# Turning the scores of the last batch but one a unit earlier, its first square root two units later, and a shorter last result

## The edit

Four things change, all in the last two batches' tails.

- The first root of batch 6 and its norm: ScalarE takes the root at k = 11 where it was k = 9, VectorE the norm at k = 10 where it was 9.
- TensorE turns the normalized tokens and the scores of batch 6 at k = 26 where it was 27, and makes `processed` at 29 where it was 30.
- One more step of filler behind the linear output of batch 7 (12 for 11).
- The last result: GpSimd makes x + xn and gelu - xn (it was x + xn and x + gelu). VectorE makes (gelu - xn) * keep0 + (x + xn). ScalarE's four products (x + xn) * keep1, and the mask keep1 for batch 7, are gone.

```diff
             pool.wait_ge(S["gel"], B)
-            nc.gpsimd.tensor_tensor(spare(4), last, gel_of(B - 1), ALU.add).then_inc(S["both_ways"], 1)
+            nc.gpsimd.tensor_tensor(spare(4), gel_of(B - 1), xn_of(B - 1), ALU.subtract).then_inc(S["both_ways"], 1)
...
-                    if k == at(t, 11):
+                    if k == 11:
                         if t == 0:
                             act.wait_ge(S["in_tail"], 16 * len(tail_loads))
                         root_t(t, 0)
...
-            def others():
-                act.wait_ge(S["both_ways"], 1)
-                act.wait_ge(S["keep"], 1)
-                for c in range(NC):
-                    nc.scalar.activation(spare(5)[:, c, :], spare(3)[:, c, :], ACT.Copy, scale=keep[:, 1, c:c + 1]).then_inc(S["others"], 1)
...
-            others()
...
-                    if t == LATE and k == 30:
+                    if t == LATE and k == 29:
                         processed(t)
...
                         linear_output(t)
-                        idle(t, 11)
-                    if k == at(t, 29):
+                        idle(t, 12)
+                    if k == (26 if t == LATE else 29):
                         turn_t(t, 1)
...
-                ins = V.tensor_scalar(keep[:, 1, :], place_t[:, :], float(KEEP), None, ALU.is_ge)
-                if t == B - 1:
-                    ins.then_inc(S["keep"], 1)
+                if t < B - 1:
+                    V.tensor_scalar(keep[:, 1, :], place_t[:, :], float(KEEP), None, ALU.is_ge)
                 lr(t, V.tensor_scalar(keep[:, 0, :], place_t[:, :], float(KEEP), None, ALU.is_lt))
...
                 for c in range(NC):
-                    dve.wait_ge(S["others"], c + 1)
-                    ins = V.scalar_tensor_tensor(res_of(B - 1)[:, c, :], spare(4)[:, c, :], keep[:, 0, c:c + 1], spare(5)[:, c, :], ALU.mult, ALU.add)
+                    ins = V.scalar_tensor_tensor(res_of(B - 1)[:, c, :], spare(4)[:, c, :], keep[:, 0, c:c + 1], spare(3)[:, c, :], ALU.mult, ALU.add)
...
-                    if k == at(t, 11):
+                    if k == (10 if t == LATE else 11):
                         tail_norm(t, 0)
```

More of the change, by code:

```diff
@@ L836, in build_rest @@
         fa = psum("fa", [P, T])
-        names = """w2s both_ways keep others none lo chain_l eps_dec in_x in_b2 in_rest_x in_last_x in_front in_tail ones2 w1s chain_f chain_t
+        names = """w2s both_ways none lo chain_l eps_dec in_x in_b2 in_rest_x in_last_x in_front in_tail ones2 w1s chain_f chain_t
                  stats_f mv_f std_f rstd_f xn_f turn_f xT_f logits exp rw rwT_ps rwT rwd rb xs z hr y ye ya yT_ps
```

## The computation

```python
x = x + attention(layernorm(x))        # 16 heads, weights 1/(eps + distance)^2
x = x + experts(layernorm(x))          # 8 experts of width 512, top 2 of 8 by softmax
x = x + linear_attention(layernorm(x)) # relu features with decay, 16 heads
x = x + token_ffn(layernorm(x))

def token_ffn(xn):                     # per batch of 512 tokens here
    scores = xn @ w_router
    top = top_k(scores, 384)
    return xn.at[top].set(gelu(xn[top] @ w_block))
```

## The kernel as it stood

| | before |
|---|---|
| time, median of 3 runs | 1422.97 us |
| profiled execution, its own time | 1423.09 us |
| its span | 1421.3 us |
| TensorE (PE) busy | 1388.2 us (98%) |
| VectorE (DVE) busy | 1091.0 us (77%) |
| ScalarE (ACT) busy | 1100.7 us (77%) |
| GpSimd (POOL) busy | 840.3 us (59%) |
| chain that ended last | PE 86%, DVE 8%, ACT 5% |

### One profiled run, no edit

How to read it: one execution, slowest core, us unless ns; L and a number is a source line. 1 busy time by engine, 2 the same in 40 slices (tenths; PEclk the granted TensorE clock), 3 DMA queues, 4 the chain that set the end, 5 groups by cost and what they waited for, 6 DMA issues and landing times.

```text
span 1421.3 us, 18230 instructions
## 1 busy us (share of the span) xinstructions
PE 1388.2 (98%) x6486; PEld 743.3 (52%) x6486; DVE 1091.0 (77%) x2046; ACT 1100.7 (77%) x951; POOL 840.3 (59%) x657
## 2 busy tenths in 40 slices
PE   8999999999999999999999999899999999999996
PEld 5444444444443444444444444445777777777675
DVE  7887887888888887887888778635677686776857
ACT  2799889979978979979979979944676776776752
POOL 4568777778778778868877876411333433333330
PEclk9999999999999999999999999999999999999999
DMA  3000110101101101101101012442011010110100
GB/s 113 1 17 17 24 46 17 23 25 38 24 17 46 24 17 33 37 17 31 39 16 32 16 30 61 115 142 106 1 68 60 8 68 1 68 60 8 68 1 15
DMA packets 45705, 54.99 MB, mean 39 GB/s; under 512 B 13808, under 2 KB 32368, under 8 KB 44464
## 3 DMA queue, kind: packets, MB, share of 16 engines
q1 hardware_dynamic: 45616, 53.84, 12.6%
HBM read 48.97 MB, written 4.85 MB: 38 GB/s over the span
## 4 chain that ended last, share of the span: by engine, by line
PE 86%; DVE 8%; ACT 5%; issue 1%; DMA 0%; DVEq 0%; SPq 0%; ACTq 0%
PE sc L406 14%; PE av L419 13%; PE z L74 12%; PE pj L74 12%; PE y L1221 8%; PE sc L401 6%; PE y L74 5%; PE pj L383 4%; PE pj L451 4%; DVE w L597 3%; PE pj L429 2%; ACT w L684 1%; ACT w L688 1%; ACT w L680 1%; DVE high L565 1%
## 5 line engine op out<-in xcount | busy, mean ns | idle before, releaser
L597 DVE TENSOR_SCALAR w<-sc 128x1024 f32<-128x1024 f32 x256 | 301.2, 1217 | 70.0 <-PE sc L406 68.9
L680 ACT ACTIVATE w<-w 128x2048 f32<-128x2048 f32 x128 | 237.5, 1904 | 123.6 <-DVE w L597 123.2
L320 POOL TENSOR_TENSOR wsum<-wsum,w 128x512 f32<-128x512 f32 x248 | 317.9, 1282 | 19.4
L969 POOL TENSOR_TENSOR hr_l<-hr,hr_h 128x512 fp32r<-128x512 f32 x112 | 151.9, 1356 | 263.1 <-ACT hr L1025 263.1
L406 PE MATMUL sc<-query,key 64*128 64x512 f32 x1024 | 243.1, 594 | 0.0
L684 ACT ACTIVATE w<-w 128x2048 f32<-128x2048 f32 x128 | 240.1, 1899 | 0.4
L688 ACT ACTIVATE w<-w 128x2048 f32<-128x2048 f32 x128 | 239.8, 1897 | 0.0
L419 PE MATMUL av<-w,vt 128*64 128x512 f32 x1024 | 233.8, 598 | 2.6 <-ACT w L688 2.5
L1025 ACT ACTIVATE hr<-z,b 128x512 f32<-128x512 f32 x256 | 173.4, 684 | 67.7 <-PE z L74 67.6
L306 POOL TENSOR_TENSOR sqq<-query 128x512 f32<-128x512 f32 x63 | 65.6, 1042 | 187.6 <-DVE query L537 147.4
L317 POOL TENSOR_TENSOR wsum<-w 128x512 f32<-128x512 f32 x124 | 159.4, 1285 | 5.2 <-ACT w L688 5.2
(11 more groups left out here) (215 smaller groups left out, 2362.5 us busy)
## 6 DMA issues: line engine op xcount, KB each, us to landing
hT<-head_recips SPq DMA_DIRECT2D x64, 256.0 KB, 3.9
rb<-routing SPq DMA_DIRECT2D x8, 2048.0 KB, 6.9
w<-in_W SPq DMA_DIRECT2D x16, 256.0 KB, 4.8
xa<-in_X SPq DMA_DIRECT2D x8, 256.0 KB, 4.5
xc<-in_X SPq DMA_DIRECT2D x8, 256.0 KB, 2.7
x<-xc SPq DMA_DIRECT2D x8, 256.0 KB, 3.9
x<-x SPq DMA_DIRECT2D x1, 1792.0 KB, 7.9
out<-prod SPq DMA_DIRECT2D x7, 256.0 KB, 2.3
```

The lines of the kernel that those rows point to most:

```text
L320: nc.gpsimd.tensor_tensor(wsum[:, u, :], wsum[:, u, :], w[:, j % 2, u, c, :], ALU.add).then_inc(s_added, 1)
L597: nc.vector.tensor_scalar(w[:, s, 2 * r:2 * r + 2, c, :], sc[:, i, :, :], 0.0, None, ALU.max).then_inc(s_d2, 1)
L680: nc.scalar.activation(w[:, j % 2, u, :, :], w[:, j % 2, u, :, :], ACT.Sqrt).then_inc(s_sqrt, 1)
```

## Forecast, written ahead of the run

All three places were taken to lie on the chain that ended last, so gains add: 1.24 + 0.85 + 0.60 = 2.69 us off 1422.97 us gives 1420.3 us, range 1418.7 to 1422.2 us.

## Measured

The kernel needs nearly the same time, 0.21% less.

| | before | after |
|---|---|---|
| median of 20 runs each | 1422.2 us (1420.4 to 1423.73) | 1419.58 us (1417.42 to 1421.31) |
| ratio after / before | | 0.9979, 95% interval 0.9973 to 0.9986 |
| span of the profiled execution | 1421.3 us | 1416.1 us |
| TensorE busy | 1388.2 us | 1385.1 us |

The kernel became faster: by 2.62 us between the medians (0.18%), and by 0.21% by the ratio, whose interval means 2.0 to 3.8 us. The two profiled spans lie 5.2 us apart, twice that, and the first thing to find in the traces is which part of the 5.2 us belongs to the change.

The account below looks back on a forecast made before the run.

Parts of the forecast that it names:

- The first root of batch 6: ScalarE's root in batch 6, taken two units later: TensorE gets back the whole 1.24 us it idled for a Relu.
- The norm: Batch 6's norm ends later, but still about half a microsecond before TensorE turns the tokens at k = 8.
- The strongest way to a slower kernel: Relu of unit 11 or norm too late, TensorE stalls some 2 us more than saved: 1423.5 us; slower had chance 0.07.
- The scores a unit earlier: Batch 6's scores: VectorE's ranks, the last weighing and the chain through batch 7 move forward, counted as 0.85 us.
- The last result without ScalarE: End of kernel: with one mask and no ScalarE, the result starts at 1416.84 instead of 1417.44, worth 0.60 us.
- The longer filler: Added filler fits in TensorE's pause and costs nothing.
- The sum: All three gains together: 1.24 + 0.85 + 0.60 = 2.69 us, or 0.19% of 1422.97 us, giving 1420.3 us.

## Review

### Why the prediction was right, with one term too small

The main cause: three delays on the path that ends the kernel were taken out, TensorE's stall behind ScalarE's early root, an expert product ahead of the scores, and ScalarE's products ahead of the last result, and all three gains reached the end. In the last 80 us, from the turn of batch 6's expert sum to the issue of the last store, the changed kernel takes 76.77 us where it took 79.61 us. Half of the 2.84 us is the root: with that one line alone the stretch took 78.19 us.

- The first root of batch 6, said to give back the 1.24 us that TensorE idled: it gave 1.42 us. ScalarE takes its program in order, so the root that waited 1.87 us for statistics held the two Relus of unit 9, whose product was ready since 1340.99 us, and TensorE ran out of work. Two units later the statistics are there first. The Trainium skill's page "TensorE: Matmul & The Clock Gate", in the section on the array as 16 sub-arrays, calls the queues of ScalarE and VectorE strict FIFO; this trace agrees, as no Relu passed the waiting root. The term was short by up to 0.18 us (0.15 us by the stretch to the ranks alone), and the step that was off is its size: the idle time of TensorE's row was taken for the whole loss. Products that follow one another without a stall start 0.23 us apart, while each row lasts 0.40 us, and the idle time counts only from the end of that row. From start to start the stall took 1.41 us (1.64 us where the changed kernel has 0.23 us). The three products behind it took 0.80 us to the next product's start, against 0.70 us for the same three in the changed kernel, which adds 0.10 us. About 0.08 us was lost again at the root's new place. The mechanism held and only this size was off.
- The norm, said to end half a microsecond ahead of TensorE's turn of the tokens: it ended 0.64 us ahead (1343.73 and 1344.37 us), and 0.41 us ahead of the load of its weights (1344.14 us). The strongest way to a slower kernel was that the Relu behind the moved root, or the norm, would come too late, at a price of some 2 us more than was saved. The Relu did come late, but little: a weight load of TensorE waited 0.25 us for it, and the three products behind took 0.77 us to the next start, where the same three took 0.69 us before. The norm was a real danger with a near edge: with the root another two units later TensorE idled 1.50 us for the norm and the tail became 2.11 us longer than with the root as changed, 0.69 us longer than before.
- The scores a unit earlier, said to move VectorE's ranks and all behind them by 0.85 us: measured 0.85 us with the whole change and 0.86 us with that part alone. It came through because VectorE was the one that set the last two weighings, in both kernels 5.89 us from the ranks' start to the last of them; TensorE's last product had room: before it ended 1.2 us ahead of the last weighing (1387.63 and 1388.85 us), after still 0.37 us (1383.82 and 1384.19 us).
- The last result without ScalarE, said to be worth 0.60 us: the stretch to the store became 0.60 us shorter. Most of it is ScalarE's first product itself: it began 0.27 us after the first mask and takes 0.41 us of the chain, and VectorE's result began 0.12 us behind that; without it the result begins 0.21 us after the mask. So 0.41 us is the product and the other 0.18 us what the way over a second engine costs on top. GpSimd's difference took 1.27 us, as the sum it replaced did (1.26 us), and ended 2.9 us before the mask began (1409.04 and 1411.98).
- The longer filler, said to cost nothing: the stretch from the last weighing to the store is 29.16 us with it, in the whole change, and without it, with the last result changed alone.
- The sum, 2.69 us off a median of three runs, gave 1420.3 us. With 20 runs the median before is 1422.2 us, 0.8 us lower, and the same sum off it gives 1419.5 us; measured were 1419.58 us. The stretches of the trace show 2.84 us, 0.15 us more than the sum, and that is the root's missing part. The ratio of 0.9979 stands at the edge of 0.2%, where the forecast put it.

What the change did not make: the two profiled spans differ by 5.2 us, and 2.42 us of that lie ahead of anything the change touches. The windows of the two traces (columns: stretch, its length, busy time of PE, PEld, DVE, ACT and POOL, granted clock, DMA share, GB/s) show where. Before:

```profile
10.00:60.00 50.00, 44.40 (x204) 24.29 (x204) 42.31 (x60) 29.57 (x20) 24.06 (x19) 0.90 0.11 29
```

After:

```profile
10.00:60.00 50.00, 44.40 (x213) 23.84 (x212) 42.88 (x61) 30.37 (x21) 26.61 (x20) 0.97 0.11 28
```

In the 50 us in which the granted clock was 0.90 of full speed TensorE got through 204 matmul instructions, at 0.97 through 213. The turn of batch 6's expert sum, at 1339.00 us before, came at 1336.58 us after, at 1338.65 us in the kernel with only the root moved (granted clock 0.93, 209 instructions), and at 1336.64 to 1337.19 us in three further kernels, all at 0.97 (the scores alone, the last result alone, and the root two units later again). The instructions up to there are the same in all six. The lead is there early: GpSimd's eighth product of the queries (sqq) started at 102.77 us before and at 100.22 us after. The granted clock was 0.81 from 16 to 20 us and 0.76 from 20 to 24 us before, so partly at the lower of its two levels (1.2 GHz against 2.4 GHz), and 1.00 in both stretches after, though TensorE was busy for 1.50 us from 16 to 20 us in either kernel. What makes the granted clock differ from run to run was not tried, and that it alone makes the lead is not shown: with only the root moved sqq came 1.04 us earlier than before, and the turn of the expert sum only 0.35 us.

### What to carry to other kernels

A wait in an in-order engine's program is paid by whatever is queued behind it: look for an operation that idles on one engine while operands for the next ones are ready, and move it behind as much of that work as its own reader leaves room for. Read the price of a stall from start to start of the products around it, and not from the idle time of the row. Work out the room on both sides first, since here two units were worth 1.42 us and two more cost 2.11 us. When the parts of a change are smaller than the scatter of the runs, compare stretches between fixed places of the traces, ahead of the change and behind it; the span would have doubled the gain here.

### What the runs showed of the hardware that was not expected

- A short stall costs more than its idle time: with 1.24 us of idle the starts on either side of it lay 1.41 us further apart, and the three products behind it took 0.80 us for 0.70.
- Much of the lead between two traces comes early. The granted clock in the window from 10 to 60 us was 0.90, 0.93 or 0.97 of full speed by run, and the same later place of the program came up to 2.4 us earlier at 0.97 than at 0.90.
- The root follows its table load at once: the load took 1.28 us from 1340.87 and the root began at 1342.16. The Trainium skill's page "ScalarE: Activation LUTs", in its section on what a table load costs, gives 1283 ns for the load, which this agrees with, and a drain of about 1380 ns on top, which this trace does not show; the measurement decides, and from the end of the Relu ahead of the load (1340.85) to the root it is 1.31 us.
